# GpSimd's order of work in the feed-forward slots of a four-layer transformer kernel

### What does this kernel compute?

```python
# layer 0: x is [B, S, D] = [32, 64, 128]
x = _ln(x + self_attention(x), ln1_g, ln1_b)             # 16 heads of 8
x = _ln(x + cross_attention(x, enc_output), ln2_g, ln2_b)
ff = jax.nn.relu(x @ ff_w1 + ff_b1) @ ff_w2 + ff_b2      # hidden 512
x = _ln(x + ff, ln3_g, ln3_b)                            # the branch that the change acts on
# layer 1: starts with an RMS norm of that row
xn = rmsnorm(x, norm1_w)       # w * x * rsqrt(mean(x*x) + eps)
h = x + mha(xn, xn, xn, ...)
hn = rmsnorm(h, norm2_w)
h = h + mha(hn, encoder_output, encoder_output, ...)
hn = rmsnorm(h, norm3_w)
h = h + moe_ffn(hn, ...)       # 8 experts, 2 of them per token
# layer 2: cross-attention and layer norm; layer 3: cross-attention and a small feed-forward part
```

### Which lines change?

GpSimd makes `rstd_f` one slot earlier, in the slot of `OFF_FY`, between the residual rows of `OFF_XT` and the root of `OFF_OUT`. It makes `rest_f` and `rrms_f` in the slot of `OFF_FN`, where ScalarE's square is made, ahead of `k_by_j`, instead of at the start of the next slot. `w_f`, a second copy of the normalised row, is gone, and ScalarE reads `x_tok` in its place. VectorE computes `n_f` as the first instruction of its slot, ahead of the reciprocal and the product of `OFF_OUT`. Two of ScalarE's waits are given as separate waits (`apart=True`).

```diff
--- before.py
+++ after.py
@@ -210,7 +210,7 @@
         stats_f = sb("stats_f", [128, 2, 6])
         mom_f = sb("mom_f", [128, 2, 2])
         spread_f, rstd_f = sb("spread_f", [128, 2, 1]), sb("rstd_f", [128, 2, 1])
-        n_f, z_f, w_f = (sb(k, [128, 2, D]) for k in ("n_f", "z_f", "w_f"))
+        n_f, z_f = (sb(k, [128, 2, D]) for k in ("n_f", "z_f"))
         meansq_f, rrms_f = sb("meansq_f", [128, 2, 1]), sb("rrms_f", [128, 2, 1])
         xn_f, sq_f = sb("xn_f", [128, 2, D]), sb("sq_f", [128, 2, D])
         rest_f = sb("rest_f", [128, 2, 1])
@@ -275,8 +275,8 @@
 
 
 
-        f_h, f_r, f_acc, f_y, f_st, f_ag, f_sp, f_rs, f_nn, f_z, f_w, f_x, f_ms, f_me, f_rr, f_xn, f_back, f_xt = (
-            sem(f"f_{k}") for k in ("h", "r", "acc", "y", "st", "ag", "sp", "rs", "nn", "z", "w", "x",
+        f_h, f_r, f_acc, f_y, f_st, f_ag, f_sp, f_rs, f_nn, f_z, f_x, f_ms, f_me, f_rr, f_xn, f_back, f_xt = (
+            sem(f"f_{k}") for k in ("h", "r", "acc", "y", "st", "ag", "sp", "rs", "nn", "z", "x",
                                     "ms", "me", "rr", "xn", "back", "xt"))
         l_h, l_r, l_acc, l_o, l_y = (sem(f"l_{k}") for k in ("h", "r", "acc", "o", "y"))
 
@@ -455,28 +455,11 @@
 
                 pr = follows(at, OFF_FN, FF)
                 if pr is not None:
-                    wait_own(pool, f_sp, pr)
-                    wait_own(pool, f_nn, pr, 2)
-                    pool.tensor_tensor(rstd_f[:, pr.p, :], spread_f[:, pr.p, :], half_neg[:, :], ALU.pow)\
-                        .then_inc(f_rs, 1)
-                pr = follows(at, OFF_FB, FF)
-                if pr is not None:
-                    wait_own(pool, f_ms, pr)
-                    wait_own(pool, f_xn, pr, 2)
-                    pool.tensor_tensor(rest_f[:, pr.p, :], meansq_f[:, pr.p, :], eps[:, :], ALU.add).then_inc(f_me, 1)
-                    wait_own(pool, f_me, pr)
-                    pool.tensor_tensor(rrms_f[:, pr.p, :], rest_f[:, pr.p, :], half_neg[:, :], ALU.pow)\
-                        .then_inc(f_rr, 1)
-
-                pr = follows(at, OFF_FN, FF)
-                if pr is not None:
                     p = pr.p
                     wait_own(pool, f_nn, pr)
                     wait_own(pool, f_x, pr, 2)
                     pool.tensor_tensor(z_f[:, p, :], n_f[:, p, :], rows[:, ROW["g3"], :], ALU.mult).then_inc(f_z, 1)
                     wait_own(pool, f_z, pr)
-                    wait_own(pool, f_xn, pr, 2)
-                    pool.tensor_tensor(w_f[:, p, :], z_f[:, p, :], rows[:, ROW["b3"], :], ALU.add).then_inc(f_w, 1)
                     pool.tensor_tensor(x_tok[:, pr.i, :], z_f[:, p, :], rows[:, ROW["b3"], :], ALU.add).then_inc(f_x, 1)
 
                 pr = at(OFF_XT)
@@ -501,6 +484,12 @@
                         wait_pair(pool, norm_d, pr)
                         pool.tensor_copy(token_rows[:, pr.i, 1, 0:D], token_rows[:, pr.i, 0, 0:D]).then_inc(r_two, 1)
 
+                pr = follows(at, OFF_FY, FF)
+                if pr is not None:
+                    wait_own(pool, f_sp, pr)
+                    wait_own(pool, f_nn, pr, 2)
+                    pool.tensor_tensor(rstd_f[:, pr.p, :], spread_f[:, pr.p, :], half_neg[:, :], ALU.pow)\
+                        .then_inc(f_rs, 1)
                 pr = at(OFF_OUT)
                 if pr is not None and POST[pr.phase] != "none":
                     p = pr.p
@@ -518,6 +507,15 @@
                         pool.tensor_tensor(shift_n[:, p, :], minus[:, p, :], rstd[:, p, :], ALU.mult).then_inc(shift_d, 1)
                     else:
                         pool.sem_inc(shift_d, 1)
+                pr = follows(at, OFF_FN, FF)
+                if pr is not None:
+                    wait_own(pool, f_ms, pr)
+                    wait_own(pool, f_xn, pr, 2)
+                    pool.tensor_tensor(rest_f[:, pr.p, :], meansq_f[:, pr.p, :], eps[:, :], ALU.add).then_inc(f_me, 1)
+                    wait_own(pool, f_me, pr)
+                    pool.tensor_tensor(rrms_f[:, pr.p, :], rest_f[:, pr.p, :], half_neg[:, :], ALU.pow)\
+                        .then_inc(f_rr, 1)
+
                 pr = at(OFF_PROJ)
                 if pr is not None:
                     p, nj = pr.p, heads(pr) // 2
@@ -1006,9 +1004,9 @@
                 pr = follows(at, OFF_FB, FF)
                 if pr is not None:
                     p = pr.p
-                    wait_own(act, f_rr, pr)
+                    wait_own(act, f_rr, pr, 0, apart=True)
                     wait_own(act, f_back, pr, 2)
-                    act.activation(xn_f[:, p, :], w_f[:, p, :], ACT.Copy, scale=rrms_f[:, p, :]).then_inc(f_xn, 1)
+                    act.activation(xn_f[:, p, :], x_tok[:, pr.i, :], ACT.Copy, scale=rrms_f[:, p, :]).then_inc(f_xn, 1)
                 pr = at(OFF_PV)
                 if pr is not None:
                     p = pr.p
@@ -1074,9 +1072,9 @@
                 pr = follows(at, OFF_FN, FF)
                 if pr is not None:
                     p = pr.p
-                    wait_own(act, f_w, pr)
+                    wait_own(act, f_x, pr, 0, apart=True)
                     wait_own(act, f_rr, pr, 2)
-                    act.activation(sq_f[:, p, :], w_f[:, p, :], ACT.Square, scale=D ** -0.5, accum_out=meansq_f[:, p, :])\
+                    act.activation(sq_f[:, p, :], x_tok[:, pr.i, :], ACT.Square, scale=D ** -0.5, accum_out=meansq_f[:, p, :])\
                         .then_inc(f_ms, 1)
                 pr = follows(at, OFF_R1, RO)
                 if pr is not None:
@@ -1184,6 +1182,13 @@
 
             def slot(at):
 
+                pr = follows(at, OFF_FN, FF)
+                if pr is not None:
+                    p = pr.p
+                    wait_own(dve, f_rs, pr)
+                    wait_own(dve, f_z, pr, 2)
+                    dve.tensor_scalar(n_f[:, p, :], y_f[:, p, :], mom_f[:, p, 0:1], rstd_f[:, p, :],
+                                      ALU.subtract, ALU.mult).then_inc(f_nn, 1)
                 pr = at(OFF_OUT)
                 if pr is not None:
                     p = pr.p
@@ -1195,13 +1200,6 @@
                     dve.tensor_tensor(heads_t[:, p, :], ps[:, B_HEADS, 0:TOK], inv[:, p, :], ALU.mult)\
                         .then_inc(heads_d, 1)
 
-                pr = follows(at, OFF_FN, FF)
-                if pr is not None:
-                    p = pr.p
-                    wait_own(dve, f_rs, pr)
-                    wait_own(dve, f_z, pr, 2)
-                    dve.tensor_scalar(n_f[:, p, :], y_f[:, p, :], mom_f[:, p, 0:1], rstd_f[:, p, :],
-                                      ALU.subtract, ALU.mult).then_inc(f_nn, 1)
                 pr = follows(at, OFF_FY, FF)
                 if pr is not None:
                     p = pr.p
```

### What does the profiler show before the change?

One profiled execution on the slowest core, in us unless ns is written; L12 is line 12 of the kernel. 1 busy time (PEld: TensorE's weight loads), 2 busy tenths in 40 slices (PEclk: granted clock), 3 DMA queues, 4 the chain that ended last, 5 costly groups with the idle time before them and its releaser, 6 DMA issues.

```text
span 685.6 us, 24245 instructions
## 1 busy us (share of the span) xinstructions
PE 590.8 (86%) x8126; PEld 434.6 (63%) x8126; DVE 500.0 (73%) x1210; ACT 481.9 (70%) x1355; POOL 411.9 (60%) x641
## 2 busy tenths in 40 slices
PE   6888889987888889999888867899998888888985
PEld 3556666765666656666655544699996556666664
DVE  2998999766666768888988864244432999988994
ACT  4688888776777778888866643455542787888994
POOL 5776776677777765455578876055554477764220
PEclk9999999999999999999999998999998999999997
DMA  7533433221344420101011101122225000000100
GB/s 203 143 92 88 109 81 79 67 52 41 81 117 115 115 80 25 31 24 34 25 35 40 33 29 43 33 62 68 66 67 142 25 25 25 25 18 19 38 28 28
DMA packets 49663, 42.04 MB, mean 61 GB/s; under 512 B 6409, under 2 KB 44173, under 8 KB 48544
## 3 DMA queue, kind: packets, MB, share of 16 engines
q1 hardware_dynamic: 41392, 23.13, 12.2%
q10 hardware_dynamic: 5904, 13.45, 8.3%
q0 software_dynamic: 2272, 4.24, 1.9%
HBM read 25.41 MB, written 14.79 MB: 59 GB/s over the span
## 4 chain that ended last, share of the span: by engine, by line
PE 37%; issue 26%; POOL 14%; DVE 13%; ACT 7%; DMA 2%; DVEq 1%; POOLq 1%; SPq 0%; ACTq 0%
POOL k_by_j L527 5%; PE ps L873 5%; PE ps L884 5%; PE ps L645 5%; PE ps L802 4%; DVE prob L1237 3%; PE ps L678 3%; PE ps L813 2%; DVE inv L1192 2%; PE ps L836 2%; POOL sorted_rows L550 2%; POOL rstd L509 2%; PE ps L846 2%; ACT prob_t L1017 1%; DVE stats L1312 1%
## 5 line engine op out<-in xcount | busy, mean ns | idle before, releaser
L527 POOL TENSOR_TENSOR k_by_j<-k_t,cst 128x1024 f32<-128x1024 f32 (+1 forms) x96 | 168.3, 1753 | 45.0 <-ACT k_t L962 29.2
L509 POOL TENSOR_TENSOR rstd<-spread,half_neg 128x1 f32<-128x1 f32 x80 | 44.9, 561 | 122.6 <-DVE spread L1316 72.7
L1068 ACT ACTIVATE prob<-prob 128x1024 f32<-128x1024 f32 (+1 forms) x96 | 95.0, 989 | 32.0 <-DVE prob L1237 31.5
L1225 DVE TENSOR_REDUCE top<-ps 128x16 f32<-128x1024 f32 (+1 forms) x96 | 108.2, 1127 | 9.2 <-PE ps L645 8.9
L678 PEld LDWEIGHTS ps<-cst,prob 128*128 128x128 f32 x704 | 76.7, 141 | 55.5 <-ACT prob L1068 39.4
L1192 DVE RECIPROCAL inv<-ps 128x128 f32<-128x128 f32 x96 | 91.7, 956 | 27.5 <-PE ps L813 23.5
L1237 DVE TENSOR_TENSOR prob<-ps,top 128x1024 f32<-128x1024 f32 (+1 forms) x96 | 108.2, 1127 | 0.7
L645 PE MATMUL ps<-k_by_j,q_t 64*64 64x512 f32 (+1 forms) x768 | 100.8, 596 | 0.2
L678 PE MATMUL ps<-cst,prob 128*128 128x128 f32 x704 | 96.4, 278 | 1.9 <-ACT prob L1068 1.8
L802 PE MATMUL ps<-prob_t,v 128*32 128x64 f32 x2816 | 60.8, 225 | 30.3 <-issue 13.5
L975 ACT ACTIVATE v<-ps 64x64 f32<-64x64 f32 x320 | 68.9, 215 | 19.3 <-PE ps L813 13.1
(11 more groups left out here) (163 smaller groups left out, 1234.1 us busy)
## 6 DMA issues: line engine op xcount, KB each, us to landing
sorted_rows<-zero_rows ACTq DMA_DIRECT2D x32, 276.2 KB, 2.7
stage_m<-in_m SPq DMA_DIRECT2D x80, 64.0 KB
mow<-in_mow SPq DMA_DIRECT2D x18, 256.0 KB, 3.0
stage_kv<-in_ctx_t SPq DMA_DIRECT2D x64, 64.0 KB
rows_in<-sorted_rows SPq DMA_DIRECT2D x39, 65.0 KB
x_t<-in_x_t SPq DMA_DIRECT2D x16, 64.0 KB, 1.9
stage_kv<-in_x_t SPq DMA_DIRECT2D x16, 64.0 KB
stage_kv<-x_t SPq DMA_DIRECT2D x16, 64.0 KB
```

The lines of the kernel that those rows point to most:

```text
L527: pool.tensor_tensor(k_by_j[:, p, 0:nj, :], k_t[:, p:p + 1, :].broadcast_to([128, nj, TOK]), cst[:, cj:cj + nj].unsqueeze(2).broadcast_to( ...
L1068: act.activation(prob[:, p, 0:w], prob[:, p, 0:w], ACT.Exp, scale=float(D // heads(pr)) ** -0.5).then_inc(exp_d, 1)
L1225: dve.tensor_reduce(top[:, p, 0:nh].rearrange("p (b h) -> p b h", b=2), sc, AX.X, ALU.max).then_inc(top_d, 1)
```

### How long did it take before?

| | before |
|---|---|
| median of 3 runs | 683.35 us (683.13 to 685.09) |
| profiled execution | 687.49 us, span 685.6 us |
| PE busy | 590.8 us (86%) |
| DVE busy | 500.0 us (73%) |
| ACT busy | 481.9 us (70%) |
| POOL busy | 411.9 us (60%) |
| chain that ended last | PE 37%, issue 26%, POOL 14%, DVE 13%, ACT 7% |
| granted TensorE clock, mean | 0.971 |

### Did it help?

The kernel now needs 3.5% less time.

The changed kernel takes 660.6 us (median of 4 runs, 657.17 to 662.46) against 684.2 us for the kernel before on the same chip. The ratio is 0.9645 (95% interval 0.9606 to 0.9684): 3.55% faster, 24 us where 17.5 were forecast.

What follows compares the result with a forecast made beforehand. It took a VectorE-GpSimd ring to set the feed-forward slot, then work: 16.9 us from 12 layer-norm slots plus 1.6 from 3 RMS slots, less about 1 for filling and draining, 17.5 us; predicted 666 us, range 660 to 676.

Steps and rivals of the forecast that it cites:

- a ring between VectorE and GpSimd through the first root: Feed-forward stretch: spread, GpSimd's root, shift, 1.90 us key copy, branch's root, VectorE's normalisation; 3.60 us from spread to n_f.
- the 2.13 us of idle time leave the ring: Feed-forward slots: with rstd_f made a slot earlier and VectorE normalising first, VectorE's 2.13 us wait before n_f goes.
- VectorE's new order: VectorE's feed-forward slot: the change lets it normalise first; no separate gain was given.
- making the second root early sets nothing: GpSimd, feed-forward slots: making rrms_f early shortens work that sets nothing here; no gain counted.
- The size of the slot that remains: Feed-forward stretch: work then limits the slot, 6.95 us for layer norm (8.36 before), 6.8 for RMS (7.33 before).
- TensorE's floor: TensorE's busy time: 7.1 us per layer-norm slot at granted clock 0.93, 6.1 per RMS slot at 1.00.
- Filling and draining: Ends of the feed-forward stretch: about 1 us taken off the gain.
- The second copy of the row worth nothing: GpSimd, feed-forward slots: dropping the second row copy shortens work that sets nothing; no gain counted.
- The way named to a slower kernel: Key copy behind a root awaiting ScalarE's square: 0.55 us in 15 slots, about 8 us, giving 691 us; slower 0.04.

### Why the prediction had the direction right and the gain too small

The kernel became 3.55% faster (660.6 us against 684.2; ratio 0.9645, 0.9606 to 0.9684) because three steps no longer stand behind GpSimd's 1.90 us key copy in a feed-forward slot: the first root (`rstd_f`), which VectorE's normalisation (`n_f`) waits for; that normalisation itself; and the second root (`rrms_f`), which ScalarE's scaled row (`xn_f`) and through it TensorE wait for. Most of it, some 19 of 24 us, is the first root together with a normalisation that starts clear of the key copy: these two edits alone gave 665.15 us, ratio 0.9715. The remaining 4 to 5 us is the second root: put back behind the key copy in the otherwise changed kernel, it gave 664.15 us, ratio 0.9713.

The profiled executions show the same steps more clearly. A slot here is the time from one key copy to the next. Over the 12 feed-forward slots beside attention with a layer norm, the 3 beside attention with an RMS norm, and the four slots of the drain, in which the branch runs empty, the kernel before took 144.8 us; with the first root early 133.6; with the normalisation first as well 124.6; with the whole change 118.9. The last step is the second root's: with it alone put back into the changed kernel, this stretch took 124.8 us.

Point by point:

- **That a ring between VectorE and GpSimd through the first root set the slot: right.** The prediction read it from VectorE's 2.13 us of idle time ahead of the normalisation in each slot. In the changed kernel those waits fell from 27.5 us in all to 3.4, and layer-norm slots went from 8.36 to 6.69 us.
- **That the 2.13 us of idle time leave the ring: right only together with VectorE's new order, which the prediction named but did not price.** With the first root moved and VectorE's order left, the kernel took 673.75 us: the normalisation, free of its wait, started while the key copy ran, and lasted 1.60 us at the median instead of 0.346, ending 0.07 to 0.09 us after the copy in all 16 cases. Placing it first in VectorE's slot brought 0.345 us and 665.15 us. In the changed kernel the place no longer matters (659.79 us with it put back), because with the second root ahead of it the copy starts later, and the normalisation gets in before it.
- **That making the second root early sets nothing, counted as no gain: this step failed.** The trace before had shown TensorE waiting 19.8 us for the row that hangs on the second root, in 14 waits, and the prediction gave it no term. With the first ring gone it became a second one, closed over two slots: TensorE's transpose to the feed-forward product, VectorE to the spread, GpSimd's root and shift for the attention row, key copy and second root, ScalarE's scaled row, TensorE again. With the second root late the layer-norm slot was 6.99 us, and 6.69 with it early: 12 x 0.30 = 3.6 us, besides its part in the drain.
- **The size of the slot that remains: too large. 6.95 us was forecast for layer norm and 6.69 measured; 6.8 for RMS and 6.54 measured.** TensorE's floor had been taken as 7.1 us a slot, its busy time at a mean granted clock of 0.93. In the kernel before, four of the 12 slots had a granted clock near 0.80, that is about 40% of the slot at the lower of the two levels (1.2 and 2.4 GHz); in each of these four TensorE had just waited 1.89 to 2.84 us for the scaled row. Its last two layer-norm slots, at 1.00, already showed the floor: 6.64 us of busy time a slot. In the changed kernel TensorE hardly waits, the granted clock is 1.00 throughout the stretch, and its busy time is 79.67 / 12 = 6.64 us a slot, 99% of the slot. That the kernel with the second root late came to 6.99, close to the forecast 6.95, is an accident: TensorE was busy for only 77.49 of its 83.84 us, at a granted clock of 1.00.
- **Filling and draining: forecast as a loss of 1 us without a reason given, measured as a gain of 3.5.** The four slots after the last full one went from 22.50 to 19.04 us. They took 21.10 us with the first root early and the normalisation first, and 21.15 with only the second root put back, so some 2.1 of the 3.5 us hang on the second root here too. This is the largest miss in the sum: by slots the gain is 20.1 + 2.4 + 3.5 = 25.9 us in the profiled executions, where 16.9 + 1.6 - 1 = 17.5 were forecast, so the drain missed 4.5 us, the layer-norm slots 3.2 and the RMS slots 0.8.
- **The second copy of the row worth nothing: right.** With it back the kernel took 660.36 us, and with the whole change 660.6.
- **The way named to a slower kernel, the second root in the old ring: a real mechanism, kept off because the first root is early too.** With only the second root moved ahead of the key copy the kernel took 706.47 us, 3.35% slower than before. The forecast price was 0.55 us a slot, the root alone; it was 1.40 (9.76 against 8.36 us). In a slot looked at, the root with its sum and the wait for ScalarE's square put the key copy off by 1.17 us.

The parts do not add: the second root ahead of the key copy costs 22 us while the first is behind it, and gains 4 to 5 once the first is ahead of it too.

### What carries over to other kernels?

In a software pipeline, look for small results that stand behind a wide instruction in an engine's order, and follow each to the engine that waits for it; price all of them together, since here freeing one made the next the limit. Add up each ring of waits over as many slots as it takes to close, and compare the result with the busy time of the busiest engine at its full granted clock, not at a mean that holds slots with a lower one. When a wait goes away, ask what the freed instruction will now run beside.

### What did the runs show of the hardware?

A VectorE tensor_scalar of 128x128 f32 in SBUF that started while GpSimd's 1.90 us tensor_tensor ran did not finish before it: it lasted until GpSimd's instruction had ended (1.10 to 1.79 us instead of 0.345, in 17 of 17 cases), and the profile counts that as VectorE busy time and not as idle time. In the 12 layer-norm slots VectorE was busy for 84.95 us with only the first root made early, and for 69.12 with the normalisation also out of the copy's way. In the changed kernel a second tensor_scalar, 128x128 from int32 to bf16, was held in the same way, for up to 1.83 us instead of 0.22. Other VectorE work kept its duration: with only the first root early, a heads product (tensor_tensor with one input in PSUM) started 0.17 us into a key copy and took its usual 0.29 us, and in the changed kernel a tensor_scalar of 128x1 took its usual 0.15 us in 15 slots in which it started during the copy. The Trainium skill, "SBUF — State Buffer", section "Who interferes with whom", says that a tensor_scalar can enter a mode that uses the port pair VectorE shares with GpSimd, and that whoever issues first holds it for the whole instruction while the other fully blocks. The traces here agree, with 1.60 us at the median against 0.346; the ports themselves are not seen in a trace.
